# A sort's one-hot comparisons read their index row from PSUM in place of SBUF

## The edit

Before the sort's comparisons VectorE copies the index row (416 f16 values, 208 words of 4 bytes) into the first 208 words of bank 7. All of VectorE's comparisons of `columns` then read it there: hot_q all 416 values, hot_d the first 128. ScalarE's share still reads `iota_r` in SBUF. As bank 7 now holds the row until the last column, the bucket ends and the buckets of the slots go to bank 5, and the first of these two matmuls waits for the end of the front (m_evac, qkv_evac) in place of the first column.

```
+        iota_ps = bank[7][:, 0:NQ // 2].bitcast(F16)
...
             step(dve.scalar_tensor_tensor(off, incl, float(SLOT), before, ALU.mult, ALU.add))
+            chain.add(dve.tensor_copy(bank[7][:, 0:NQ // 2], iota_q.bitcast(F32)))
             step(dve.tensor_scalar(off, off, -1.0, None, ALU.add))
...
                     if c % 2 == 0:
-                        dve.tensor_scalar(hot_d, iota_r[0:P, :], col(slot_r), col(val_dst), ALU.is_equal, ALU.mult)
-                    dve.tensor_scalar(hot_q, iota_q[0:P, :], col(slot_q), col(pow_loc), ALU.is_equal,
+                        dve.tensor_scalar(hot_d, iota_ps[0:P, 0:128], col(slot_r), col(val_dst), ALU.is_equal, ALU.mult)
+                    dve.tensor_scalar(hot_q, iota_ps[0:P, :], col(slot_q), col(pow_loc), ALU.is_equal,
                                       ALU.mult).then_inc(s.col_hot_ok, 1)
...
-            step(dve.tensor_copy(ends, bank[7][0:NB, 0:1]))
+            step(dve.tensor_copy(ends, bank[5][0:NB, 0:1]))
...
-            dve.tensor_scalar(edge_bucket, bank[7][0:1, 0:NQ], float(NB - 1), None, ALU.min)
+            dve.tensor_scalar(edge_bucket, bank[5][0:1, 0:NQ], float(NB - 1), None, ALU.min)
...
-            pe.wait_ge(s.sort_rows_ok, 2)
-            pe.wait_ge(s.col_hot_ok, 1)
-            mm(bank[7][0:NB, 0:1], tri_in, n_col, start=True, stop=True).then_inc(s.sort_mm, 1)
             pe.wait_ge(s.m_evac, T)
             pe.wait_ge(s.qkv_evac, T)
+            pe.wait_ge(s.sort_rows_ok, 2)
+            mm(bank[5][0:NB, 0:1], tri_in, n_col, start=True, stop=True).then_inc(s.sort_mm, 1)
...
-            mm(bank[7][0:1, 0:NQ], ones[0:NB, 0:1], past_end, start=True, stop=True).then_inc(s.sort_mm, 1)
+            mm(bank[5][0:1, 0:NQ], ones[0:NB, 0:1], past_end, start=True, stop=True).then_inc(s.sort_mm, 1)
```

## The program it belongs to

```
xn  = layernorm(x)
gnn: msgs = mlp(xn[dst]);  agg = segment_sum(msgs, src);  mlp(xn + agg)
mix: q, k, v = xn @ Wqkv.T + bqkv, 8 heads of 32;  q and k normalised
     y = A * sum_ij qn_i qn_j kv_ij + B * qn @ kv + C * vsum     (kv_ij over all pairs of k's entries)
     mix = (y[1:] / y[0]) @ Wproj.T + bproj
x   = x + gnn + mix
ffn: 16 experts, the best 2 of each token, 256 -> 512 -> 256, residual and layernorm
out = x + ffn(layernorm(x))
```

## Baseline

| | us |
|---|---|
| median of 3 runs | 1749.08 (1747.83 to 1751.52) |
| the profiled execution's own time | 1741.06 |
| its span, first to last instruction | 1739.3 |
| PE, PEld, DVE, ACT, POOL busy | 1166.9, 761.4, 1056.0, 544.3, 1039.9 |

### One profiled run, no edit

The page is one execution under the profiler, slowest core; times in us unless marked ns, Lnnn a source line. Parts: engine busy times, 40 slices in busy tenths (PEclk is TensorE's granted clock), DMA queues, the critical chain, the costliest instruction groups (busy, mean ns, idle before and its releaser), DMA issues.

```text
span 1739.3 us, 26789 instructions
## 1 busy us (share of the span) xinstructions
PE 1166.9 (67%) x6968; PEld 761.4 (44%) x6969; DVE 1056.0 (61%) x2116; ACT 544.3 (31%) x1435; POOL 1039.9 (60%) x1165
## 2 busy tenths in 40 slices
PE   3889566666666446756666767666679549999920
PEld 2656212221222223433434434334458449999910
DVE  5993599999999735444444544444444653343346
ACT  1556544434443112222222222222224212332312
POOL 3697567777877866655555656566520046775525
PEclk8999777777776767888778888779789769999965
DMA  5001000000000144434334444444446422222274
GB/s 137 28 30 38 19 1 0 0 0 0 0 0 0 31 133 127 121 116 121 119 115 120 122 118 127 136 146 145 117 95 203 139 79 70 69 72 70 70 190 116
DMA packets 57120, 145.12 MB, mean 83 GB/s; under 512 B 11117, under 2 KB 24909, under 8 KB 56944
## 3 DMA queue, kind: packets, MB, share of 16 engines
q0 software_dynamic: 33488, 101.80, 20.0%
q1 hardware_dynamic: 23584, 42.74, 8.4%
HBM read 124.91 MB, written 19.59 MB: 83 GB/s over the span
## 4 chain that ended last, share of the span: by engine, by line
PE 41%; DVE 25%; another core or an unknown queue 11%; issue 10%; POOL 4%; DMA 3%; DVEq 3%; ACT 2%; SPq 1%; POOLq 0%; ACTq 0%
DVE big L1166 7%; PE bank L1753 7%; PE bank L1999 7%; PE bank L2010 6%; DVE node_buf L1250 4%; PE bank L1699 3%; DVE big L1165 2%; DVE big L1304 2%; PE bank L1814 2%; PE bank L1717 2%; POOL big L626 2%; PE bank L1794 2%; PE bank L1655 1%; PE bank L1913 1%
## 5 line engine op out<-in xcount | busy, mean ns | idle before, releaser
L709 POOL DMA_INDIRECT big<-msg_rows,big x416 | 404.5, 972 | 265.4 <-issue 89.3
L1250 DVE TENSOR_TENSOR node_buf<-node_buf,bank 125x256 f32 x416 | 173.9, 418 | 362.2 <-PE bank L1753 167.0
L686 POOL TENSOR_TENSOR big<-big 125x512 f32<-125x512 f32 x200 | 240.1, 1230 | 92.5 <-PE bank L1717 92.5
L1166 DVE TENSOR_SCALAR big<-const,big 125x416 bf16<-125x416 f16 x400 | 253.8, 674 | 8.0 <-PE bank L1699 8.0
L1699 PE MATMUL bank<-big 125*128 125x416 bf16 x400 | 134.1, 415 | 150.2 <-DVE big L1166 135.4
L1753 PE MATMUL bank<-big 128*128 128x256 bf16 x1248 | 201.0, 304 | 35.7 <-DVE node_buf L1250 26.1
L1753 PEld LDWEIGHTS bank<-big 128*128 128x128 bf16 x1248 | 123.6, 107 | 108.1 <-DVE node_buf L1250 43.7
L925 ACT ACTIVATE big<-bank 128x500 f32<-128x500 f32 (+1 forms) x208 | 107.9, 571 | 191.9 <-remote 153.1
L1699 PEld LDWEIGHTS bank<-big 125*128 125x128 f16 x400 | 39.2, 100 | 256.3 <-DVE big L1166 166.5
L861 ACT ACTIVATE big<-const,big 125x128 f16<-125x128 f16 x200 | 80.0, 401 | 204.1 <-PE bank L1699 188.0
L1165 DVE TENSOR_SCALAR big<-const,big 125x128 f16<-125x128 f16 x200 | 116.4, 582 | 40.7 <-PE bank L1699 40.7
(11 more groups left out here) (297 smaller groups left out, 2263.2 us busy)
## 6 DMA issues: line engine op xcount, KB each, us to landing
big<-L_ffn_w SPq DMA_DIRECT2D x32, 512.0 KB
big<-msg_rows,big POOLq DMA_INDIRECT x416
big<-moe_rows SPq DMA_DIRECT2D x10, 560.0 KB
msg_rows<-big SPq DMA_DIRECT2D x25, 187.5 KB
xn_rows<-mid POOLq DMA_DIRECT2D x5, 625.0 KB, 5.9
x_buf<-x SPq DMA_DIRECT2D x5, 560.0 KB
big<-xn_rows SPq DMA_DIRECT2D x5, 560.0 KB
out<-big SPq DMA_DIRECT2D x5, 560.0 KB
```

The costliest lines, as they stand in the source:

```text
L686: pool.tensor_tensor(pairs[:, h, :].rearrange("p (d i) -> p d i", i=DH), k[:, h, 0:DH].unsqueeze(1).broadcast_to([P, 16, DH]), windows(k[: ...
L709: pool.indirect_dma_start(msgs[k], None, msg_rows, bass.IndirectOffsetOnAxis(idx_ring[:, half, k:k + 1], 0)).then_inc(msgs_in[k], 16)
L1166: dve.tensor_scalar(hot_q, iota_q[0:P, :], col(slot_q), col(pow_loc), ALU.is_equal, ALU.mult).then_inc(s.col_hot_ok, 1)
L1250: dve.tensor_tensor(rows, rows, agg_ps[2 * half + j][0:P, :], ALU.add).then_inc(s.agg_add, 1)
```

## Measured

The kernel now needs 4.7% less time.

The changed kernel takes 1665.49 us (median of 4 runs, 1659.95 to 1672.09), the kernel before 1748.45 (4 runs): 0.9525 of it, 95% interval 0.9487 to 0.9563, 83 us less. Forecast were 1655 and a range of 1642 to 1702. The profiled execution was the slowest of the four, 1672.09 us with a span of 1670.4, so in the profiles the difference is 69 us.

The account below looks back on a forecast made before the run. VectorE, held beside GpSimd's products, was taken to bound the K tiles at 15.78 us each. Saving 96 us there and losing 2 before them gave -94 us, from 1749.08 to 1655 us; range 1642 to 1702.

Parts of the forecast that it names:

- Held or not: VectorE's comparisons beside GpSimd's products: reading the index row from PSUM they are no longer held, against 1.14 us each before.
- the rival with 1781 us: Comparisons stay held beside GpSimd's products because of their SBUF scalars or result; 32 us slower, chance 0.06.
- The rate: VectorE's comparisons from PSUM: 0.52 ns per two-byte element, so two columns take 1.06 us.
- The one-element rival: Comparisons read PSUM one element at a time, VectorE stays the bound at 14.5 us a tile; 1725 us, chance 0.13.
- my own mechanism: K tiles run at GpSimd's pace, 11.2 to 12 us each; 1643 to 1664 us, chance 0.46.
- the larger fixed part: Rival: each comparison's fixed time is larger from PSUM, VectorE stays the bound at 12.0 us a tile; 1665 us, chance 0.12.
- the 0.15 us of L1268: A one-element PSUM instruction taking 0.15 us in all, cited against 62 more fixed cycles (0.065 us) per PSUM comparison.
- GpSimd as the next bound: In the K tiles GpSimd sets the pace once VectorE is freed, about 11.6 us a tile.
- 23 x (15.78 - 11.6) = 96 us: Saving over the 23 K tiles beside column comparisons, each going from 15.78 to 11.6 us.
- the last tile unchanged: The last K tile, held by the unpacking, was to stay as it was and give no saving.
- The start of the K tiles: Slower free comparisons before GpSimd's first K tile instruction at 204.67 delay it by 1.8 us.
- The copy: Copying the index row into PSUM takes at most 0.4 us, hidden before VectorE's 40.75 us idle time; cost 0.

Follow-up runs that it names:

- e9_pool_gap: The changed kernel, with GpSimd waiting for the end of each of its own products before it starts the next; 1654.16 us, 0.9520 of the kernel before.
- e7_ksum_psum: The changed kernel, with k_sum, one of the two small tiles of VectorE's K instructions, also in PSUM; 1690.64 us, 0.9724 of the kernel before.

## Review

### Why the prediction was right, and where it was off

- Held or not: right. No comparison from PSUM is held, with its two scalars in SBUF and its two-byte result (494 ns at most in the changed kernel, 560 in any two-byte run), and the rival with 1781 us is out. Its evidence was one instruction, L1220 in the earlier trace rows.
- The rate: right. Forecast 0.48 us for L1169, measured 479 ns; from start to start 1.05 us for two columns (195.61 to 196.66 in the trace after), forecast 1.06. The one-element rival would have shown 0.69, as the f32 row does (707 ns); its time was 1725, and that kernel took 1709.
- The time alone would not have told this from a rival: 1665 lies just outside the 1643 to 1664 that I gave my own mechanism and in the band of the larger fixed part (1655 to 1675). It got there by the long tiles, which no rival of mine had, so the number confirms neither. The 1.05 us decides against the larger fixed part: L1168 starts 0.25 us ahead of the next instruction, L1169 0.40, which at 0.52 ns an element leaves 0.18 us, no more than the 0.19 from SBUF. The 62 cycles more that the Trainium skill (VectorE: DVE Perf Modes, The TRN2 errata) would give, 0.065 us each, would make a pair of columns 1.25 us, and no row shows it. My argument against it, the 0.15 us of L1268, was no argument: by that same section 120 cycles and one element are 0.126 us, an estimate, which 0.15 doesn't exclude.
- GpSimd as the next bound: right, at 11.6 to 11.8 us for 18 of 23 tiles, 11.6 forecast. With the holds gone, moving 0.68 us off it took 0.68 us off the tile. GpSimd's waits fell to 20.0 us where I had said a few, and VectorE's idle time is small (7.5 us of 250) since the long holds count as busy.
- The term that was mis-sized is 23 x (15.78 - 11.6) = 96 us: five tiles take 15.2, and it measured 76.3. I had L1197 held as before, for 1.33 us, and L1191 not at all. Measured, L1200, the old L1197, is free (409 ns median) and L1194, the old L1191, is held up to 11.30 us. The five long tiles cost 5 x 3.5 = 17.5 of the missing 20 us. The 0.41 us of L1191 in the earlier trace rows came from its place: it started 0.07 us behind the first product after GpSimd's wait, and it was that product that got longer (1.5 us). I also had the last tile unchanged; the end of the stage gave 3.6 us, by no reasoning of mine, so that 77.9 us came out of a forecast 94.
- The start of the K tiles: L674 starts at 206.76 for 204.67, 2.1 us later, 1.8 forecast. The copy took 377 ns and cost nothing. TensorE's granted clock in the stage rose from 0.72 to 0.84, as expected, and it never was the bound.
- What I had not weighed: before, VectorE was the bound and GpSimd came to a wait in every tile (3.88 us), where VectorE can get in. With VectorE faster GpSimd runs on without a wait for whole tiles. The long holds last until its next wait, and `e9_pool_gap` shows that gaps end them; that the faster VectorE is what brought them on fits all of this, but no run tests it by itself.

### What to carry to other kernels

Where two engines hold each other up, look at which operand does it, one instruction at a time: the row to look for is one of the same size with its source elsewhere that runs unheld beside the same neighbour. Then follow every other instruction that shares the trait: freeing the many can leave the few to be held for a whole run of the neighbour's work. Here moving the two K operands as well gave 0.9362 for 0.9525, and moving one of the two (0.9724) was worse than moving neither.

### What the runs showed that I had not expected

The Trainium skill (SBUF — State Buffer, Who interferes with whom) says that who issues first has the shared ports for the whole instruction and the other blocks. The holds of 1.14 to 1.4 us agree. The holds of 9 to 17.5 us do not: VectorE's instruction stays out while up to two runs of eight products and the instructions between follow each other, and gets in when GpSimd comes to a wait. It happened to instructions with two SBUF inputs (L1194, 11.29 us; L1201, 14.39) and to single-source ones from SBUF (L1220, 16.30; L1230, 17.46), never to one that read PSUM beside at most one SBUF input, and not where GpSimd waited for its own previous product.

The start within the product is a condition, but not the whole of it. In the two profiles of the change and in `e7_ksum_psum`, L1194 and L1201 were never held long when they started 0.7 us or more into a product; of 27 starts 0.17 to 0.55 us into one, 18 became long holds and 9 ended with that product. What stays open is what tells the 9 from the 18: in the changed kernel L1194 at 243.96, 0.18 us behind the start of a product, took 1.26 us, and the one at 255.62, 0.19 us behind a like one, 11.30.
